# Level weights 0 to 5 in 32-column tiles, placed by ScalarE, with three of eight scaled probabilities on VectorE

## The chip, the cores and the metric

One Trainium2 chip runs the program on its eight NeuronCores, with one launch. Each core has TensorE (PE), VectorE (DVE), ScalarE (ACT), GpSimd (POOL), a queue for transfers (SP) and its own on-chip memory. The metric is the device time in microseconds of the slowest core, as the median of several runs; less is better. No data passes between cores: two cores share one of the four sequences, do the whole attention layer on it and half of its last feed-forward block.

## What is computed

A decoder layer in float32 on x of 4 sequences x 256 tokens x 256 features: a gated-slot attention, an expert layer that chooses by token id, and a mixture of six small experts, each followed by a layer norm over `x + layer(x)`. The change is inside the attention. Cut to what matters of the reference:

```python
q, k, v, w = short_conv(h @ Wq, cq), short_conv(h @ Wk, ck), short_conv(h @ Wv, cv), short_conv(h @ Ww, cv)
g = jax.nn.log_sigmoid(h @ Wf1 @ Wf2)          # 16 heads of 128 columns each
beta = jax.nn.sigmoid(h @ Wb)
def step(carry, xs):                            # over the 256 tokens
    gt = jnp.exp(g_t)
    bw = b_t[:, :, None] * w_t
    Sk = Sk * gt[:, :, None, :] + k_t[..., :, None] * bw[:, :, None, :]
    Sv = Sv * gt[..., None] + bw[..., None] * v_t[:, :, None, :]
    s = jnp.einsum('bhd,bhdm->bhm', q_t, Sk) * SCALE
    a = jax.nn.softmax(s, axis=-1)
    o_t = jnp.einsum('bhm,bhmd->bhd', a, Sv)
```

## The kernel before

The scan over tokens is not run step by step. A token pair (source j, target t) is treated on the level at which both fall in one block of 2, 4, ... 256 tokens and in different halves of it; level l has halves of 2^(l-1) tokens. Slots and features lie on the 128 partitions. On each level the decays from the source to the middle of the block (`q_of`, already times beta and w) and from the middle to the target (`p_of`) are separate products, so the output of token t is a sum over sources of `weight[j, t] * v[j]`, with weight = sum over slots of `q_of[slot, j] * p_of[slot, t] * a[slot, t]`.

The 16 heads are done in four groups of four (`G = 4`, index h; the text calls a group "round 0" to "round 3"). One round holds 4 heads x 256 tokens = 1024 columns, in `NBLK = 8` blocks of 128 tokens. All engines run the same loop over h (`heads(...)`), each with its own queue written out by hand; semaphores are the only links. A round has three parts: the logits (levels 1 to 8: pairs, suffix transposes, level products), the softmax, and the weight part, which is what is changed here. While round h runs, the projections and convolutions of round h+1 are done in 12 pieces that stand between the steps (`piece(i)` on TensorE, `act_tap` and `act_gates` on ScalarE, `dve_taps` on VectorE).

The weight part, in TensorE's order:

- L705 to L710: the diagonal weights (source = target), as eight full 128x128 products `bw_t` x `a_t` into two PSUM banks; only the diagonal of each is of use. The first half starts when VectorE has copied half 0 of the transposed probabilities to `a_t` (`ats[0]`, L1230), the second when ScalarE has copied half 1 (`ats[1]`, L1048).
- piece 8, level 2, piece 9, levels 3, 4, 5, pieces 10 and 11, the sums for the next norms of w (`w_norms`), then levels 1, 6, 7, 8, in `W_ORDER = (2, 3, 4, 5, 1, 6, 7, 8)`; place k in that order is what semaphores count. Levels 2 to 5 are eight products each with 128 stationary and 64 moving columns (L737); level 1 is one sum with a matrix of ones (L547); level 6 is 16 products of 32 x 32 columns and level 7 eight of 64 x 64 (L732); level 8, which crosses blocks, four of 128 x 128 (L741).
- `diagonal(h + 1)` (two 512-column sums), then the output products `wd_t` x `vc_t` and `wx_t` x `vc_t` (L761, L764), which need all weights placed.

GpSimd multiplies the eight `ap_t` = `a_t` x `p_of` (L1484), one a level, in a ring of three buffers; then the beta product of the next round (`w_beta`, L1415). VectorE, after the copy of half 0 and ten convolution taps, sums the numerators (L1244) and puts the weights in place in `wd_t` with predicated copies: two for the diagonal (L1252), one for each of levels 1 to 7 (L1264), with masks of one byte that GpSimd spread over all blocks at the start (L1404). Each level waits for the copy of the one before, since two PSUM banks take turns. ScalarE copies level 8 to `wx_t` (L1054) behind the logarithms of the next norms (L912), then takes their exponentials (L917), on which VectorE's `bw_t` (L1146) and so the next round's levels depend.

An fp32 product shows as two records of PE and two of PEld in the trace: eight products are sixteen records.

## Time and profile before

| | us |
|---|---|
| median of three runs | 318.62 (317.23 to 318.83) |
| the profiled execution | 318.08 |
| its span, first to last instruction, slowest core (7) | 316.3 |
| spans of the eight cores | 312.7 to 316.3 |
| TensorE busy (products) | 290.9 |
| VectorE busy | 217.2 |
| ScalarE busy | 197.0 |
| GpSimd busy | 159.6 |

So 1.8 us of the profiled execution lie outside the span. Rounds 0 to 3 have their weight parts at 74 to 95, 134 to 155, 196 to 218 and 250 to 266 us; from 273 us on come the expert layers. Engines overlap, so busy times don't add up to the span; what counts is what ends last at each wait.

### The profile page before, as it was taken

The page shows a single profiled execution, that of the slowest core. Times are in us where ns is not written, and L with a number is a line of the kernel's source. Part 1 is how long each engine was busy: PE and PEld are TensorE (multiplying, and loading weights), DVE is VectorE, ACT ScalarE, POOL GpSimd, SP SyncE. Part 2 cuts the span into 40 slices and gives each one's busy share as a digit, 9 for nine tenths or more (in the row PEclk, how much of TensorE's full clock was granted, in tenths as well). Part 3 has the DMA queues.
Part 4 walks back from the last instruction along what each step waited for, and adds up shares of the span by engine and source line. Part 5 has one row for each costly group of instructions (what it writes and reads, how often), then busy time and mean ns, then how long its engine had stood idle before and what let it go on. Part 6 is the DMA issues. An engine that isn't in the chain of part 4 may idle for free. (4 is left out here: it accounts for less than half of the span.)

```text
span 316.3 us, 5504 instructions; the slowest of 8 cores (312.7 to 316.3 us)
## 1 busy us (share of the span) xinstructions
PE 290.9 (92%) x1984; PEld 253.6 (80%) x1984; DVE 217.2 (69%) x432; ACT 197.0 (62%) x416; POOL 159.6 (50%) x140
## 2 busy tenths in 40 slices
PE   5999899999988999999899999999989897999694
PEld 5677698988957899897789998968878697788592
DVE  1486698989846898895658989955755653446462
ACT  1388989858667994595688846956894402313060
POOL 0215199555656984174787831747899372000000
PEclk9799999999999999999999999999999899999879
DMA  6958631101011222021030000017410000000000
GB/s 177 309 100 273 227 141 51 62 24 67 35 39 63 67 68 66 15 87 33 2 133 3 1 2 0 0 39 275 127 74 3 0 2 2 0 0 0 2 1 17
DMA packets 6251, 20.47 MB, mean 65 GB/s; under 512 B 832, under 2 KB 1232, under 8 KB 5968
## 3 DMA queue, kind: packets, MB, share of 16 engines
q1 hardware_dynamic: 6224, 20.12, 19.9%
q8 instruction: 16, 0.26, 0.4%
q14 instruction: 11, 0.09, 0.1%
HBM read 19.97 MB, written 0.15 MB: 64 GB/s over the span
## 5 line engine op out<-in xcount | busy, mean ns | idle before, releaser
L1113 DVE SCALAR_TENSOR_TENSOR pre<-j,taps_t,pre 128x255 f32<-128x255 f32 (+2 forms) x192 | 77.9, 472 | 15.5 <-ACT pre L870 15.4
L507 PE MATMUL j<-x_t,wts 128*128 128x256 f32 x256 | 62.2, 387 | 4.7 <-DVE pre L1113 2.4
L507 PEld LDWEIGHTS j<-x_t,wts 128*128 128x128 f32 x256 | 47.3, 192 | 14.2 <-issue 8.7
L1484 POOL TENSOR_TENSOR ap_t<-a_t,lev 128x512 f32<-128x512 f32 x28 | 36.2, 1310 | 40.6 <-ACT a_t L1048 24.9
L1464 POOL TENSOR_TENSOR s_t<-s_t,tm_t 128x512 f32<-128x512 f32 x28 | 35.9, 1284 | 19.4 <-DVE tm_t L1197 19.1
L870 ACT ACTIVATE pre<-j,taps_t 128x256 f32<-128x256 f32 x64 | 26.7, 470 | 22.1 <-PE j L507 22.1
L1264 DVE COPY_PREDICATED wd_t<-msk,t 128x512 f32<-128x512 uint8 (+1 forms) x28 | 25.0, 892 | 17.0 <-PE t L547 7.9
L737 PEld LDWEIGHTS t<-ap_t,lev 128*128 128x128 f32 x256 | 30.4, 195 | 1.9 <-issue 1.5
L737 PE MATMUL t<-ap_t,lev 128*128 128x64 f32 x256 | 30.3, 276 | 1.2 <-DVE wd_t L1264 1.2
L666 PE MATMUL s<-am_t,rt_t 128*128 128x128 f32 x224 | 29.9, 278 | 1.4 <-issue 0.6
L666 PEld LDWEIGHTS s<-am_t,rt_t 128*128 128x128 f32 x224 | 27.2, 192 | 2.6 <-issue 1.0
L1197 DVE TENSOR_TENSOR tm_t<-s,lev 128x512 f32<-128x512 f32 x28 | 19.3, 691 | 12.9 <-PE s L666 12.9
L1497 POOL TENSOR_TENSOR sm<-sm 128x2 f32<-128x2 f32 (+1 forms) x3 | 2.0, 654 | 48.8 <-DVE sm L1310 48.8
L630 PEld LDWEIGHTS m<-pre,ap_t 128*128 128x128 f32 x192 | 24.6, 191 | 1.3 <-issue 0.5
L630 PE MATMUL m<-pre,ap_t 128*128 128x128 f32 x192 | 25.4, 275 | 0.0
L1441 POOL TENSOR_TENSOR lev<-lev 128x512 f32<-128x512 f32 x20 | 24.7, 1234 | 0.0
L1433 POOL TENSOR_TENSOR lev<-lev 128x512 f32<-128x512 f32 x20 | 22.7, 1137 | 3.4 <-ACT lev L981 3.4
L1006 ACT ACTIVATE rt_t<-t 128x512 f32<-128x512 f32 x28 | 16.4, 586 | 9.7 <-PE t L646 9.7
L1014 ACT ACTIVATE a_t<-lev 128x512 f32<-128x512 f32 x24 | 15.4, 642 | 4.2 <-POOL lev L1441 2.7
L1180 DVE TENSOR_TENSOR am_t<-m,cst 128x512 f32<-128x512 f32 x24 | 16.4, 683 | 1.0 <-PE m L630 1.0
L933 ACT ACTIVATE ap_t<-pre 128x512 f32<-128x512 f32 x24 | 15.1, 631 | 2.3 <-PE m L630 2.3
L875 ACT ACTIVATE pre<-pre 128x1024 f32<-128x1024 f32 x16 | 16.2, 1047 | 0.1
(187 smaller groups left out, 563.3 us busy)
## 6 DMA issues: line engine op xcount, KB each, us to landing
wts<-in_w_proj SPq DMA_DIRECT2D x16, 512.0 KB, 4.6
wts<-in_w_mix SPq DMA_DIRECT2D x1, 2259.0 KB, 9.8
wts<-in_w_low SPq DMA_DIRECT2D x8, 256.0 KB, 3.6
beta_b<-beta_scratch SPq DMA_DIRECT2D x4, 512.0 KB, 5.2
wo_t<-in_w_o SPq DMA_DIRECT2D x4, 512.0 KB, 6.2
pre<-in_w_ctx SPq DMA_DIRECT2D x1, 1024.0 KB, 5.8
cst<-in_consts SPq DMA_DIRECT2D x1, 576.0 KB, 10.7
og_t<-in_masks SPq DMA_DIRECT2D x1, 288.0 KB, 9.8
```

The lines of the kernel that those rows point to most:

```text
L507: mm = nc.tensor.matmul(out, wts[:, o:o + P], x_t[:, c * T:(c + 1) * T], start=(c == 0), stop=(c == DC - 1))
L630: mm = nc.tensor.matmul(out[:, b * P:(b + 1) * P], left_stationary(keys, kl_t, b, l), right_of_batch(queries, b, l), start=True, stop=True)
L666: mm = nc.tensor.matmul(out[:, b * P:(b + 1) * P], buf(rt_t, l)[:, b * P:(b + 1) * P], buf(am_t, l)[:, b * P:(b + 1) * P], start=True, sto ...
L737: mm = nc.tensor.matmul(out[:, i * w2:(i + 1) * w2], q_of(par, l)[:, i * P:(i + 1) * P], ap[:, i * w2:(i + 1) * w2], start=True, stop=True)
L870: nc.scalar.activation(pt(par, which)[:, s * T:(s + 1) * T], J[i % 2][:, j * T:(j + 1) * T], ACT.Copy, scale=tap_col(h, s, which, TAPS - 1 ...
L1113: nc.vector.scalar_tensor_tensor(y[:, n:T], J[i % 2][:, j * T:(j + 1) * T - n], tap_col(h, s, which, TAPS - 1 - n), y[:, n:T], ALU.mult, A ...
L1197: nc.vector.tensor_tensor(compact(buf(tm_t, l), l), compact(SP_[l % 2][:, :], l), decay, ALU.mult).then_inc(sms, 1)
L1264: nc.vector.copy_predicated(right(wd_t[rows, :], l), compact(msk[rows, (l - 1) * HALF:l * HALF], l), compact(TP[k % 2][rows, :], l)).then_ ...
L1433: nc.gpsimd.tensor_tensor(halves(p_of(par, l), u)[:, :, 1, :], hp[:, :, 1, :], hp[:, :, 0, u - 1:u].to_broadcast([P, N // (2 * u), u]), AL ...
L1441: nc.gpsimd.tensor_tensor(halves(q_of(par, l), u)[:, :, 0, :], halves(qv, u)[:, :, 0, :], hp[:, :, 1, u - 1:u].to_broadcast([P, N // (2 * ...
L1464: nc.gpsimd.tensor_tensor(dst, dst, src, ALU.add).then_inc(sas, 1)
L1484: nc.gpsimd.tensor_tensor(compact(ap_t[:, k % APS * HALF:(k % APS + 1) * HALF], l), right(a_t[:, :], l), factor, ALU.mult).then_inc(aps, 1)
```

## The change

Everything stays as it was but the weight part and what feeds it.

- The diagonal and levels 1 to 5 pair only tokens of the same 32. They become 32 products each over 32-token tiles (`near_tiles`): 32 stationary columns, and 32 (diagonal) or 16 (levels) moving ones. Tile q of a block writes PSUM partitions 32q to 32q+31, so the results of a level are 128 partitions x 128 columns, not x 512. Level 1 now has products of its own (with `bw_t`) and no longer the sum with ones.
- VectorE selects them into a new small tensor `ws_t` (128 x 256): one multiplication with a diagonal mask and five predicated copies of 128 columns. ScalarE then moves `ws_t` into `wd_t` with four copies of 32 partitions x 256, and level 7 with one. VectorE moves level 6 with two plain copies of 32 partitions.
- VectorE makes the scaled probabilities of places 2, 4 and 6 (levels 3, 5 and 6), GpSimd the other five, in a ring of six buffers.
- The diagonal waits for both halves of `a_t`. The PSUM banks rotate over four (`WB`), so from place 4 on a level waits for the selection three or four places back. `diagonal(h + 1)` waits, between its halves, for ScalarE's copy of level 8.
- The masks come as bytes, already repeated (80 KB, before 288 KB), straight into `msk`; GpSimd's eight mask copies are gone. The constants are 32 columns wider.

```diff
 W_ORDER = (2, 3, 4, 5, 1, 6, 7, 8)
+W_SMALL = 5
+TS = 32
 HALF = N // 2
...
-APS = 3
+APS = 6
+AP_VECTOR = (2, 4, 6)
...
+    ws_t = sbuf("ws_t", NBLK * TS)
...
+    WB = [SP_[0], SP_[1], TP[0], TP[1], SP_[0], SP_[1], TP[0], TP[1], SP_[1]]
...
-        sp.dma_start(og_t[:, 0:M_BLOCK], a["masks"]).then_inc(d_msk, 16)
+        sp.dma_start(msk[:, :], a["masks"]).then_inc(d_msk, 16)
...
         def diagonal(h):
             pe.wait_ge(qks, 2 * h + 1)
             for half in range(2):
+                if half and h > 0:
+                    pe.wait_ge(wxs, h)
                 cols = slice(half * HC, (half + 1) * HC)
                 mm = sum_slots(SP_[half][:, :], qk_t[:, cols])
             mm.then_inc(qkb, 1)
...
-            for half in range(2):
-                pe.wait_ge(ats[half], h + 1)
-                for i in range(4 * half, 4 * half + 4):
-                    mm = nc.tensor.matmul(SP_[half][:, i % 4 * P:(i % 4 + 1) * P], bw_t[:, i * P:(i + 1) * P],
-                                          a_t[:, i * P:(i + 1) * P], start=True, stop=True)
-            mm.then_inc(w_d, 1)
+            def near_tiles(bank, stationary, moving, width):
+                for i in range(NBLK):
+                    for q in range(P // TS):
+                        n = i * (P // TS) + q
+                        mm = nc.tensor.matmul(bank[q * TS:(q + 1) * TS, i * width:(i + 1) * width],
+                                              stationary[:, n * TS:(n + 1) * TS], moving[:, n * width:(n + 1) * width],
+                                              start=True, stop=True)
+                return mm
+
+            pe.wait_ge(ats[0], h + 1)
+            pe.wait_ge(ats[1], h + 1)
+            near_tiles(WB[0], bw_t, a_t, TS).then_inc(w_d, 1)
             piece(2 * T_G)
 
             for k, l in enumerate(W_ORDER, 1):
-                pe.wait_ge(aps, 8 * h + k)
-                if k <= 2:
+                if k in AP_VECTOR:
+                    pe.wait_ge(apv, vector_products(h, k))
+                else:
+                    pe.wait_ge(aps, pool_products(h, k))
+                if k in (2, 3):
                     pe.wait_ge(mxs, 2 * h + 2)
-                else:
-                    pe.wait_ge(wps, 8 * h + k - 1)
-                out = TP[k % 2]
+                elif 4 <= k <= 7:
+                    pe.wait_ge(wsl, 6 * h + k - 3)
+                elif k == 8:
+                    pe.wait_ge(wsl, 6 * h + 6)
+                out = WB[k]
                 ap = ap_t[:, k % APS * HALF:(k % APS + 1) * HALF]
...
-                if l == 1:
-                    mm = sum_slots(out[:, :], ap)
-                    mm.then_inc(w_d, 1)
-                    continue
-
-                if l in (LEVELS - 2, LEVELS - 1):
-                    u = 1 << (l - 1)
+                if l <= W_SMALL:
+                    mm = near_tiles(out, q_of(par, l), ap, TS // 2)
+                elif l == 6:
                     for i in range(NBLK):
-                        for o in range(0, w2, u):
-                            mm = nc.tensor.matmul(out[2 * o:2 * o + u, i * w2 + o:i * w2 + o + u],
-                                                  q_of(par, l)[:, i * P + 2 * o:i * P + 2 * o + u],
-                                                  ap[:, i * w2 + o:i * w2 + o + u], start=True, stop=True)
-                elif l < LEVELS:
+                        for o in range(0, w2, TS):
+                            mm = nc.tensor.matmul(out[2 * o:2 * o + TS, i * TS:(i + 1) * TS],
+                                                  q_of(par, l)[:, i * P + 2 * o:i * P + 2 * o + TS],
+                                                  ap[:, i * w2 + o:i * w2 + o + TS], start=True, stop=True)
+                elif l == 7:
                     for i in range(NBLK):
-                        mm = nc.tensor.matmul(out[:, i * w2:(i + 1) * w2], q_of(par, l)[:, i * P:(i + 1) * P],
+                        mm = nc.tensor.matmul(out[0:w2, i * w2:(i + 1) * w2], q_of(par, l)[:, i * P:i * P + w2],
                                               ap[:, i * w2:(i + 1) * w2], start=True, stop=True)
...
                 diagonal(h + 1)
                 pe.wait_ge(lnr, 2 * h + 4)
 
-            pe.wait_ge(wps, 8 * h + 8)
+            pe.wait_ge(wps, 4 * (h + 1))
+            pe.wait_ge(w6s, 2 * (h + 1))
+            pe.wait_ge(w7s, h + 1)
             pe.wait_ge(wxs, h + 1)
...
                 act_logs(act, h + 1)
+            act.wait_ge(wsl, 6 * h + 6)
+            tiles = lambda x, w: x.rearrange("p (i t) -> p i t", t=w)
+            for q in range(P // TS):
+                rows = slice(q * TS, (q + 1) * TS)
+                nc.scalar.activation(tiles(wd_t[rows, :], P)[:, :, q * TS:(q + 1) * TS],
+                                     tiles(ws_t[rows, :], TS), ACT.Copy).then_inc(wps, 1)
+            act.wait_ge(w_d, 9 * h + 8)
+            nc.scalar.activation(wd_t[0:P // 2, :].rearrange("p (i t) -> p i t", t=P)[:, :, P // 2:P],
+                                 WB[7][0:P // 2, :].rearrange("p (i t) -> p i t", t=P // 2), ACT.Copy).then_inc(w7s, 1)
             act.wait_ge(w_d, 9 * h + 9)
-            nc.scalar.activation(wx_t[:, :], TP[LEVELS % 2][:, :], ACT.Copy).then_inc(wxs, 1)
+            nc.scalar.activation(wx_t[:, :], WB[8][:, :], ACT.Copy).then_inc(wxs, 1)
...
+            def scaled_probs(k):
+                l = W_ORDER[k - 1]
+                nc.vector.tensor_tensor(compact(ap_t[:, k % APS * HALF:(k % APS + 1) * HALF], l), right(a_t[:, :], l),
+                                        p_right(par, l), ALU.mult).then_inc(apv, 1)
...
@@ -1230,7 +1273,12 @@
             nc.vector.tensor_copy(a_t[:, 0:HC], MP[0][:, :]).then_inc(ats[0], 1)
             if not last:
                 dve_taps(dve, h + 1, nxt, CONV_PIECES - 2, range(2, TAPS))
+            dve.wait_ge(ats[0], h + 1)
+            dve.wait_ge(ats[1], h + 1)
+            scaled_probs(2)
+            if not last:
                 dve_taps(dve, h + 1, nxt, CONV_PIECES - 1)
+            scaled_probs(4)
             if last:
                 dve.wait_ge(d_tail[0], 16)
...
             nc.vector.tensor_reduce(zs, a_n[:, :].rearrange("p (i m) -> p i m", m=P), AX.X, ALU.add).then_inc(zrs, 1)
 
+            next_weights(h, 1)
+            if h > 0:
+                dve.wait_ge(wps, 4 * h)
+            tiles = lambda x, w: x.rearrange("p (i t) -> p i t", t=w)
+            nc.vector.tensor_tensor(tiles(ws_t[:, :], TS), tiles(WB[0][:, 0:NBLK * TS], TS),
+                                    diag_mask.unsqueeze(1).to_broadcast([P, NBLK, TS]), ALU.mult).then_inc(wsl, 1)
+
+            dve.wait_ge(zrs, h + 1)
+
+            nc.vector.scalar_tensor_tensor(zz, zs, NORM_EPS, zs, ALU.mult, ALU.mult).then_inc(zzs, 1)
...
-            next_weights(h, 1)
-            for half in range(2):
-                cols = slice(half * HC, (half + 1) * HC)
-
-                cp = nc.vector.copy_predicated(wd_t[:, cols], msk[:, M_DIAG + half * HC:M_DIAG + (half + 1) * HC],
-                                               SP_[half][:, :])
-                if half:
-                    cp.then_inc(wps, 1)
-
-            dve.wait_ge(zrs, h + 1)
-
-            nc.vector.scalar_tensor_tensor(zz, zs, NORM_EPS, zs, ALU.mult, ALU.mult).then_inc(zzs, 1)
-            for k, l in enumerate(W_ORDER[:-1], 1):
-                dve.wait_ge(wps, 8 * h + k)
+                dve.wait_ge(d_msk, 16)
+            for k, l in enumerate(W_ORDER[:W_SMALL], 1):
+                dve.wait_ge(wsl, 6 * h + k)
                 next_weights(h, k + 1)
-                rows = slice(0, P // 2 if l == LEVELS - 1 else P)
-                nc.vector.copy_predicated(right(wd_t[rows, :], l), compact(msk[rows, (l - 1) * HALF:l * HALF], l),
-                                          compact(TP[k % 2][rows, :], l)).then_inc(wps, 1)
+                nc.vector.copy_predicated(right(ws_t[:, :], l), compact(msk[:, (l - 1) * TR:l * TR], l),
+                                          compact(WB[k][:, 0:TR], l)).then_inc(wsl, 1)
+                if k == 2:
+                    scaled_probs(6)
                 if k == 2 and not last:
                     qk_product(h + 1, nxt)
                 if k == 4 and not last:
                     qk1_product(h + 1, nxt)
+            next_weights(h, 7)
+            for o in range(0, P, 2 * TS):
+                rows = slice(o, o + TS)
+                nc.vector.tensor_copy(tiles(wd_t[rows, :], P)[:, :, o + TS:o + 2 * TS],
+                                      tiles(WB[6][rows, 0:NBLK * TS], TS)).then_inc(w6s, 1)
             if not last:
                 first_logits(h + 1, nxt)
...
-
-        def spread_mask(l):
-            w = M_RIGHT if l < LEVELS else P
-            src = og_t[:, (l - 1) * M_RIGHT:(l - 1) * M_RIGHT + w]
-            nc.gpsimd.tensor_copy(msk[:, (l - 1) * HALF:(l - 1) * HALF + NBLK * w].rearrange("p (i t) -> p i t", t=w),
-                                  src.unsqueeze(1).to_broadcast([P, NBLK, w])).then_inc(mks, 1)
-
-        for l in range(1, LEVELS - 2):
-            spread_mask(l)
-
...
-                if is_first(h):
-                    spread_mask(l + 1)
...
             for k, l in enumerate(W_ORDER, 1):
+                if k in AP_VECTOR:
+                    continue
                 if k > APS:
                     pool.wait_ge(w_d, 9 * h + k - APS + 1)
-                factor = compact(bwg_t[:, :], 1) if l == 1 else p_right(par, l)
```

## Rows read from the trace of the kernel before

**Rows 1.** The page, its first part: busy time, share and instructions of each engine.
```profile
PE 290.9 (92%) x1984; PEld 253.6 (80%) x1984; DVE 217.2 (69%) x432; ACT 197.0 (62%) x416; POOL 159.6 (50%) x140
```
**Rows 2.** Windows: start:end, length, each engine's busy us (records), granted clock, DMA share.
```profile
74.00:95.30 21.30, 19.93 (x164) 16.51 (x164) 15.12 (x23) 15.73 (x23) 13.70 (x10) 1.00 0.17 58
134.00:155.50 21.50, 20.13 (x165) 16.62 (x165) 15.32 (x24) 15.73 (x23) 13.71 (x10) 1.00 0.16 50
249.50:252.50 3.00, 3.00 (x17) 3.00 (x18) 2.13 (x4) 0.60 (x1) 1.97 (x2) 0.60 0.00 0
```
**Rows 3.** Timeline, round 1's weight part, TensorE: start, length, engine, line, operation, records.
```profile
134.33 2.02 PE L709 MATMUL s<-a_t,bw_t 128*128 128x128 f32 x16
136.19 1.03 PE L511 MATMUL j<-f_t,wts 128*128 128x256 f32 x4
138.79 1.08 PE L511 MATMUL j<-f_t,wts 128*128 128x256 f32 x4
142.01 3.76 PE L737 MATMUL t<-ap_t,lev 128*128 128x64 f32 x32 [0.41 <-DVE wd_t L1264]
145.60 1.95 PE L511 MATMUL j<-g_t,wts 128*128 128x256 f32 x8
147.38 1.88 PE L547 MATMUL m<-rt_t,ones_f 128*128 128x512 f32 x4
150.05 0.59 PEld L732 LDWEIGHTS t<-ap_t,lev 128*32 128x32 f32 x32 [0.76 <-issue]
151.69 1.12 PE L732 MATMUL t<-ap_t,lev 128*64 128x64 f32 x16 [0.94 <-DVE wd_t L1264]
152.73 0.97 PEld L741 LDWEIGHTS t<-ap_t,lev 128*128 128x128 f32 x8
155.45 0.61 PE L761 MATMUL m<-vc_t,wd_t 128*128 128x128 f32 x4
```
**Rows 4.** The same timeline: ScalarE, GpSimd and VectorE around it.
```profile
134.10 4.03 DVE L1113 SCALAR_TENSOR_TENSOR pre<-j,taps_t,pre 128x254 f32<-128x254 f32 x10
134.34 0.60 ACT L1048 ACTIVATE a_t<-m 128x512 f32<-128x512 f32 x1 [0.42 <-PE m L700]
135.08 5.24 POOL L1484 TENSOR_TENSOR ap_t<-a_t,lev 128x512 f32<-128x512 f32 x4 [6.53 <-ACT a_t L1048]
150.58 1.27 ACT L912 ACTIVATE rt_t<-m,sm 128x512 f32<-128x512 f32 x2
151.43 2.35 POOL L1415 TENSOR_TENSOR pre<-pre,beta_b 128x1024 f32<-128x1024 f32 x1
154.42 1.14 ACT L917 ACTIVATE rt_t<-rt_t 128x512 f32<-128x512 f32 x2
```
**Rows 5.** The same timeline: VectorE and GpSimd with two SBUF inputs each at one time.
```profile
145.84 1.27 POOL L1484 TENSOR_TENSOR ap_t<-a_t,lev 128x512 f32<-128x512 f32 x1 [0.51 <-PE t L737]
146.50 1.16 DVE L1138 TENSOR_TENSOR qk_t<-pre 128x512 f32<-128x512 f32 x1
```
**Rows 6.** Groups by shape: busy us, mean ns of one, idle before (first L1138: min/median/max).
```profile
L1138 DVE TENSOR_TENSOR qk_t<-pre x4: 684/1161/1170, 34.2 to 208.5; 128x512 f32<-128x512 f32 x4
L1264 DVE COPY_PREDICATED wd_t<-msk,t 128x512 f32<-128x512 uint8 x24 | 22.1, 920 | 14.6 <-PE t L547 7.9 <-PE t L737 6.4
L1319 DVE TENSOR_TENSOR tm_t<-m,pre 128x256 f32<-128x256 f32 x2 | 0.8, 424 | 2.3 <-PE m L813 2.3
L1244 DVE TENSOR_REDUCE sm<-am_t 128x8 f32<-128x1024 f32 x4 | 4.8, 1209 | 0.0
L995 ACT ACTIVATE lev<-lev 128x256 f32<-128x256 f32 x4 | 1.7, 413 | 0.0
L1054 ACT ACTIVATE wx_t<-t 128x512 f32<-128x512 f32 x4 | 2.4, 597 | 20.9 <-PE t L741 20.9
```
**Rows 7.** Timeline, round 3's weight part.
```profile
249.68 0.89 DVE L1239 SCALAR_TENSOR_TENSOR f_t<-g_t,f_t 128x256 f32<-128x256 int32 x2
249.79 0.60 ACT L1048 ACTIVATE a_t<-m 128x512 f32<-128x512 f32 x1 [0.42 <-PE m L700]
265.80 0.68 PE L761 MATMUL m<-vc_t,wd_t 128*128 128x128 f32 x4 [0.78 <-ACT wx_t L1054]
```

41 lines of the change are left out of this document (24 added, 17 removed).

## The prediction

> **What bounds the kernel now.** I read the page first [rows 1]: TensorE is busy 290.9 of 316.3 us, nobody else above 217. Then the windows by stage [rows 2]: in round 1's weight part TensorE is busy 20.13 of 21.50 us at the full granted clock, the others 13 to 17. Then the timeline of that part [rows 3, 4], where the order of the queue can be seen. Its holes on TensorE are few: 0.41 us ahead of level 4 and 0.94 us ahead of level 7, both for VectorE's predicated copy. So the part is bound by TensorE, and only what shortens its queue, or the chain that ends it, counts. The chain that ends it: sums for the norms (147.38 to 149.26), ScalarE's logarithms (to 151.85), and, in parallel, levels 1, 6, 7, 8, then the copy of level 8, then the output products at 155.45. Round 0 has the same records and the same busy times within 0.3 us in its window [rows 2], and round 2 the same code, so I work round 1 out and take it three times. In round 3 there are no pieces between the steps [rows 7].
>
> **A set of 32 small products.** The row nearest is level 6 (two tiles of 32 columns taking turns): 32 records in 0.59 us, 18 ns each [rows 3]. A near set has 64 records, so 2 x 0.59 = 1.18 us if the spacing stays. Level 7, with one tile of 64, has 16 records in 1.12 us, 70 ns each [rows 3]; half the columns and two tiles side by side make 17.5 ns of that, which is what level 6 shows, so the spacing seems to be each tile's own load, shared among tiles. Four tiles would halve it: 0.59 us for a set. Between 0.59 and 1.18 I take the middle, 0.89 us, since four tiles are new but the row explains itself by tiles. Before, levels 4 and 5 took 3.76 us together, 1.88 each, the diagonal 2.02 us, level 1 about 1 us (half of the four-record sums, 1.88) [rows 3]. On paper TensorE thus loses 1.1 + 4 x 1.0 + 0.1 = 5.2 us of work a round. Most of it can't be had, as follows.
>
> A change between tiles and the whole array costs something too: the loads of level 6 don't start ahead of the end of the sums in front of them (0.76 us of idle loads), and those of level 8 start at 152.73, when level 7's products end at 152.81 [rows 3]. I put 0.1 us on each of the changes that lie on the chain.
>
> **The start of the part.** The diagonal now waits for ScalarE's half of `a_t`, which is ready at 134.34 + 0.60 = 134.94 [rows 4], so it starts at 135.05 instead of 134.33 [rows 3] and ends at 135.9; piece 8 comes at about 136.0 (before 136.19), level 2 at 137.1, done by 138.1. GpSimd's first product is there at 136.39. So far 0.9 us are won.
>
> **VectorE's products, and what is queued behind them.** Two SBUF inputs on VectorE and a GpSimd instruction don't run together: `qk_t` starts at 146.50 while GpSimd's product runs from 145.84 to 147.11, and ends at 147.66 [rows 5]; alone it takes 0.68 us [rows 6]. It thus waited for the end of the other. VectorE's product costs 0.68 us plus such a wait. Ten taps take 4.03 us, 0.40 each [rows 4]. After four of them, at 135.7, VectorE asks for product 2 with GpSimd in its first product (from 135.08, 1.31 each, four in 5.24 [rows 4]); it runs from 136.39 to 137.07. Behind it are six taps, to 139.5, and for these piece 9 waits (it refills their PSUM bank): piece 9 moves from 138.79 to 139.6, so the 0.9 us won are lost again. Product 4 waits for a GpSimd instruction again and ends at 140.4; then come the sum of the numerators, 1.21 us, and the diagonal's selection, 0.42 us by a row of 256 columns [rows 6]: 142.0. Level 5 waits for that.
>
> Piece 9 ends at 140.5 (0.92 us between starts), then levels 3, 4 and 5 with 0.89 each and one change: 143.3. Before, level 5 ended at 145.6. Pieces 10 and 11 take 1.78 us, the sums 1.88 [rows 3], with a change 0.1: the sums end at 147.1 instead of 149.26.
>
> **What ends the part.** ScalarE's table load and logarithms take 151.85 - 149.26 = 2.6 us behind the sums [rows 3, 4]: 149.7. Meanwhile TensorE does levels 1, 6, 7 and 8 (0.9, 0.6, 1.1, 1.0 with changes) to about 150.9. VectorE: a small instruction with two SBUF inputs is held to the end of GpSimd's last product (143.0), product 6 to the end of `w_beta` (2.35 us [rows 4], 145.5) and done at 146.2; the two query-key products 1.2 and 0.7; small copies of 128 columns at 0.3 to 0.5 each (a quarter of the columns of the 0.92 us row [rows 6]). The fifth selection is at about 149.2, so it hides just behind the logarithms. Then ScalarE, and this is new on the path: four copies of 32 partitions x 256 at 0.41 (the 256-column row), level 7 and level 8 at 0.60 each [rows 6]: 2.85 us, 152.55. The second half of `diagonal(h + 1)` waits for that, 0.45 us and 0.1 of latency: output products at 153.1, before 155.45. **2.35 us** a round. With 1.18 us a set it is 153.9 and 1.55 us; with 0.59 it is VectorE's fifth selection (149.2) that ends last, and 152.65, 2.8 us. The exponentials (1.14 us [rows 4]) and `bw_t` move by nearly the same, and from there the next round is bound by TensorE, so the shift is kept.
>
> **Round 3.** `a_t` is ready at 250.39, the output products start at 265.80 [rows 7]. Without pieces the set of small products is no longer what is late. VectorE does two products, three token instructions (two of them 0.89 us [rows 7]), the 1.21 us sum and the selection before level 5 may start. If each of these with two inputs waits out one GpSimd product, the selection is at 259.5, and 1.2 + 1.2 + 0.6 + 1.1 + 1.1 us of levels and 0.6 of copy follow: 265.2, a gain of 0.6. If the token instructions go in one stretch the selection is at 257.1 and the gain 3.0. I take the middle, 1.8: no row tells them apart. Level 8's copy again ends the part, not ScalarE's placing.
>
> **Costed at nothing.** GpSimd's mask copies ran while it had no other work or ahead of a beta product bound by its transfer; the smaller mask transfer frees the queue by under a microsecond where TensorE waits for taps. The doubled number of records of TensorE is fetched in the background; if that shows, it is as "issue" inside a near set. From round 3's outputs on nothing changes.
>
> **Sum.** 3 x 2.35 + 1.8 = 8.9 us of the profiled execution's 318.08: 309.2. That execution lies 0.5 below the median of the runs, so **309.7**. The unknown costs alone reach from 3 x 2.8 + 3.0 = 11.4 (307.2) to 3 x 1.55 + 0.6 = 5.3 (313.4).
>
> **Rivals.** (a) *VectorE is passed over.* When GpSimd has its next product queued, VectorE's may wait not for one but for all that may run. GpSimd can do four in a row (to 140.32) before its fifth needs a result of level 3, which needs VectorE's own product. Then product 2 ends at 141.0, the taps at 143.4, piece 9 runs at 143.5, level 5 ends at 147.2, the sums at 151.0 instead of 149.26, and output products come 1.5 us later than before: 3 x 1.5 + 1 for round 3 = 5.5, **324**. It turns to a loss from two further instructions of 1.31 us waited out, as 2.35 us are then spent. For it: GpSimd's four products follow each other with no gap [rows 4]. Against: `qk_t` got its turn right at the end of one [rows 5], but nothing was queued there. The Trainium skill, SBUF — State Buffer, section "SBUF: two separate sides", says that whichever of the two starts first has the shared ports for its whole instruction. By that rule the trace agrees for one instruction [rows 5]; who has the next turn no row here shows.
>
> (b) *Small products have a floor of their own.* One tile alone would have 35 ns a record (half of level 7's 70), two side by side have 18 [rows 3]. If four tiles with twice the records in a row do worse than two, half way back to one tile, a record costs 26 ns and a set 1.7 us: levels 3 to 5 end at 145.9, the sums at 149.7, the output products come at 155.6, nothing won in a round, nor in round 3: **318**, no change. Against it stands level 6, which keeps 18 ns through 32 records [rows 3], so I give it little. The Trainium skill, TensorE: Matmul & The Clock Gate, section "Wait — 56ns, not 53.3ns?", has a floor of some 25 ns from start to start however small the product, which would make it so; the row of level 6 is already below it.
>
> (c) *The clock.* In round 3 TensorE had 0.60 of its clock in 249.5 to 252.5 [rows 2], after stalls in the softmax. If the new stall ahead of level 5 (up to 3 us) brings the lower level back at the output products and the projection behind them, some 5 us of work take up to twice as long: **314**, with the rest as forecast.
>
> **Chances.** Forecast 0.72 (its own range 307.2 to 313.4), (a) 0.10, (b) 0.07, (c) 0.06, other mishaps 0.05. The range of 8 in 10 takes in (c) and some of the unknown, 306.5 to 316.5; (a) and (b) stay out. A measurement of this kernel can tell about 0.5%, 1.6 us, from no change: faster 0.82, same 0.07, slower 0.11.
>
> **What would show it.** Right: near sets of 64 records in 0.6 to 1.2 us; product 2 of VectorE 0.7 to 1.4 us long, ending when no GpSimd product runs; piece 9 waiting for taps; ScalarE's six copies in a row just ahead of the output products, which start 18.0 to 18.9 us after the old start of the diagonal (before 21.1) in rounds 0 to 2. Wrong: GpSimd's first four products unbroken with VectorE in one long product beside them (a); sets of 1.7 us (b); a granted clock under 0.9 from 256 us on (c). The forecast also falls if the next round doesn't keep the shift, with a new hole on TensorE before its level 2.

## The result, and the profile after

The changed kernel takes 319.81 us (median of 20 runs, 317.66 to 323.18), the kernel before 318.71 us (20 runs beside them): a ratio of 1.0037, interval 1.0020 to 1.0053. The forecast of 309.7 us (306.5 to 316.5) missed: no gain, rather a loss of 0.4%. The ratios here compare runs in which the cores of both halves of the chip ran alike, while medians are of all runs; where no ratio is given, too few such runs were had.

The page of the profiled execution (318.15 us), its first line, TensorE's, and what the instruction queue moved:

```profile
span 316.4 us, 7926 instructions; the slowest of 8 cores (312.3 to 316.4 us)
...
PE 273.6 (86%) x3192; PEld 233.9 (74%) x3192; DVE 218.2 (69%) x440; ACT 205.6 (65%) x436; POOL 144.7 (46%) x120
...
q8 instruction: 25, 0.41, 0.5%
```

TensorE's work did shrink, from 290.9 [rows 1] to 273.6 us, and the span did not. The instructions grew from 5504 to 7926, and the packets of the queue q8, which carries instructions, from 16 to 25. With 0.41 MB in 25 packets one has 16 KB. The 2 x 3192 records of TensorE are 24.9 times 256, the 2 x 1984 before 15.5 times: one packet seems to be 256 of TensorE's instructions.

The timeline of TensorE in round 1 on the slowest core (5), which answers to [rows 3]:

```profile
137.36 0.75 PE L730 MATMUL s<-a_t,bw_t 128*32 128x32 f32 x64 [0.78 <-ACT a_t L1077]
138.17 1.10 PE L529 MATMUL j<-f_t,wts 128*128 128x256 f32 x4
139.20 0.42 PE L730 MATMUL s<-ap_t,lev 128*32 128x16 f32 x26
140.69 0.52 PE L730 MATMUL s<-ap_t,lev 128*32 128x16 f32 x38 [1.07 <-issue]
141.91 1.10 PE L529 MATMUL j<-f_t,wts 128*128 128x256 f32 x4 [0.69 <-DVE pre L1151]
142.94 0.97 PE L730 MATMUL t<-ap_t,lev 128*32 128x16 f32 x84
145.67 0.56 PE L730 MATMUL t<-ap_t,lev 128*32 128x16 f32 x44 [1.77 <-issue]
146.16 0.72 PE L730 MATMUL s<-ap_t,lev 128*32 128x16 f32 x64
146.81 1.99 PE L529 MATMUL j<-g_t,wts 128*128 128x256 f32 x8
148.64 1.88 PE L565 MATMUL m<-rt_t,ones_f 128*128 128x512 f32 x4
```

A near set takes 0.75 us, less than the 0.89 taken. But twice TensorE stands still in the middle of a set, with nothing that it waits for but "issue". The same records stand behind such holes on nearly every core: record 63 of level 5 in round 0, 26 of level 2 and 84 of levels 3 and 4 in round 1, 30 and 88 in round 2. From 26 to 84 lie 38 + 4 + 84 = 126 records, 252 instructions with their weight loads.

Round 0, around its hole, and the windows of that stretch (each line: from and to, length, busy time of PE, PEld, DVE, ACT and POOL, granted clock, DMA share, GB/s):

```profile
79.20 1.79 PE L529 MATMUL j<-f_t,wts 128*128 128x256 f32 x4 [1.99 <-DVE pre L1151]
80.92 1.91 PE L730 MATMUL t<-ap_t,lev 128*32 128x16 f32 x128
82.64 0.79 PE L730 MATMUL s<-ap_t,lev 128*32 128x16 f32 x63
85.70 0.18 PE L730 MATMUL s<-ap_t,lev 128*32 128x16 f32 x1 [2.27 <-issue]
85.83 3.32 PE L529 MATMUL j<-g_t,wts 128*128 128x256 f32 x8
88.94 2.27 PE L565 MATMUL m<-rt_t,ones_f 128*128 128x512 f32 x4
```

```profile
84.00:87.00 3.00, 1.30 (x5) 1.02 (x5) 3.00 (x1) 0.00 (x0) 2.11 (x1) 0.88 0.01 3
87.00:90.00 3.00, 3.00 (x8) 2.02 (x7) 1.28 (x4) 1.66 (x4) 0.00 (x0) 0.55 0.02 5
```

One record of level 5 comes 2.27 us late, the clock is granted at 0.55 afterwards (1.00 in the kernel before), and the pieces of g take 3.32 us where round 1 needs 1.99. The clock was also low ahead of the hole (0.74 and 0.69 in 78 to 81 and 81 to 84 us, where the kernel before has 1.00): behind the wait of 1.99 us for its taps, piece 9 takes 1.79 us for 1.10.

Round 3, VectorE and then TensorE, to hold against [rows 7]:

```profile
250.63 2.60 DVE L1240 TENSOR_TENSOR ap_t<-a_t,lev 128x512 f32<-128x512 f32 x2 [1.04 <-ACT a_t L1077]
253.16 1.36 DVE L1284 TENSOR_SCALAR f_t<-g_t 128x256 f32<-128x256 int32 x1
254.56 3.01 DVE L1287 SCALAR_TENSOR_TENSOR f_t<-g_t,f_t 128x256 f32<-128x256 int32 x2
...
258.62 0.41 DVE L1298 TENSOR_TENSOR ws_t<-s,cst 128x256 f32<-128x256 f32 x1
```

```profile
259.18 1.06 PE L730 MATMUL s<-ap_t,lev 128*32 128x16 f32 x64 [3.68 <-DVE ws_t L1298]
```

```profile
250.00:253.00 3.00, 1.35 (x84) 1.25 (x88) 2.37 (x2) 0.53 (x1) 2.33 (x2) 0.52 0.02 5
```

The token instructions took 0.28 us and, two of them together, 0.89; now 1.36 and 3.01. The granted clock was 0.52 in 250 to 253 us already, ahead of the wait of 3.68 us, and 0.50 from 253 to 262, and the set takes 1.06 us.

How long a weight part is, from the start of ScalarE's copy of `a_t` to the first output product, as the median over the eight cores:

| kernel | round 0 | 1 | 2 | 3 | sum |
|---|---|---|---|---|---|
| before | 21.11 | 21.11 | 21.11 | 15.57 | 78.9 |
| changed | 23.01 | 20.20 | 19.91 | 15.95 | 79.1 |
| 64-column tiles (experiment 3) | 19.34 | 19.34 | 19.34 | 17.92 | 75.9 |
| 64 columns, round 3 on GpSimd (experiment 7) | 19.34 | 19.34 | 19.34 | 13.11 | 71.1 |

Between the parts next to nothing moved (39.1, 40.9 and 32.3 us before and after), so the next rounds keep a shift.

### The profile page after: what moved, and what is told of

Its sections match the earlier page's. It is cut to its first block and busy times, and to the rows that moved or that the text cites. A ratio compares the mean times of both kernels' runs of the same rounds, so it can differ in the third digit from the quotient of the medians.

```text
span 316.4 us, 7926 instructions; the slowest of 8 cores (312.3 to 316.4 us)
## 1 busy us (share of the span) xinstructions
PE 273.6 (86%) x3192; PEld 233.9 (74%) x3192; DVE 218.2 (69%) x440; ACT 205.6 (65%) x436; POOL 144.7 (46%) x120
## 5 line engine op out<-in xcount | busy, mean ns | idle before, releaser
L1522 POOL TENSOR_TENSOR ap_t<-a_t,lev 128x512 f32<-128x512 f32 x16 | 25.1, 1582 | 26.6 <-ACT a_t L1077 25.5
L650 PE MATMUL m<-pre,ap_t 128*128 128x128 f32 x192 | 25.4, 275 | 0.0
L1455 POOL TENSOR_TENSOR pre<-pre,beta_b 128x1024 f32<-128x1024 f32 x4 | 9.9, 2470 | 22.5 <-DMA beta_b<-beta_scratch 22.5
L1240 DVE TENSOR_TENSOR ap_t<-a_t,lev 128x512 f32<-128x512 f32 x12 | 16.5, 1383 | 1.0 <-ACT a_t L1077 1.0
L962 ACT ACTIVATE ap_t<-pre 128x512 f32<-128x512 f32 x24 | 15.1, 628 | 2.3 <-PE m L650 2.3
L1184 DVE TENSOR_TENSOR bw_t<-pre,rt_t 128x1024 f32<-128x1024 f32 x4 | 4.9, 1226 | 15.1 <-ACT rt_t L946 15.1
```

What stands on the lines that cost most here:

```text
L650: mm = nc.tensor.matmul(out[:, b * P:(b + 1) * P], left_stationary(keys, kl_t, b, l), right_of_batch(queries, b, l), start=True, stop=True)
L1240: nc.vector.tensor_tensor(compact(ap_t[:, k % APS * HALF:(k % APS + 1) * HALF], l), right(a_t[:, :], l), p_right(par, l), ALU.mult).then_i ...
L1522: nc.gpsimd.tensor_tensor(compact(ap_t[:, k % APS * HALF:(k % APS + 1) * HALF], l), right(a_t[:, :], l), p_right(par, l), ALU.mult).then_i ...
```

## The experiments

My theory after the traces: TensorE executes the small records faster than its instructions arrive; the holes cost their length, and where they are long also the clock. The rivals: VectorE's share of the products or the ring of six; the small tiles by themselves; the clock alone.

**1. VectorE's share, the ring, and the holes' place.** All products back on GpSimd in the changed kernel:

```diff
-AP_VECTOR = (2, 4, 6)
+AP_VECTOR = ()
```

> The changed kernel with all eight scaled probabilities back on GpSimd, in the ring of six buffers. In the changed kernel VectorE's products took 1.38 us on average (alone 0.68) and GpSimd's 1.58 (before 1.31), and in round 3 level 5 waited 3.7 us for the diagonal's selection, behind two VectorE products and three token instructions, each held by a GpSimd product. Theory 'shared inputs': without VectorE's products piece 9 starts about 1.4 us earlier in rounds 0 to 2, and round 3's output products come 2 to 3 us earlier, together 2 to 6 us off the changed kernel: 314 to 318 us. Rival 'TensorE's supply and clock': the holes named issue inside the near sets stay where they are and so does the clock of 0.50 in round 3; the time stays within 1 us of the changed kernel's 319.8.

322.18 us (before beside it 320.12), ratio 1.0019, 0.9981 to 1.0056, and not the 314 to 318 of the theory. The holes stand at the same records, and a further one in level 5 of round 3. The parts are 21.45, 19.66, 19.67 and 15.84 us by the medians, 2.5 us less in all than in the changed kernel, but in round 0 the cores lie between 19.69 and 24.51, and the slowest core decides. VectorE's share doesn't make the loss, and without it the time is the same within what these runs can tell.

The kernel before with six buffers:

```diff
-APS = 3
+APS = 6
```

> The kernel before with the ring of six buffers alone, everything else as it was. GpSimd may run six products ahead. In the kernel before TensorE waited 0.94 us a round for the predicated copy of level 6 and hardly for GpSimd. Theory: worth under 0.5 us, 318.2 to 318.9; rival, that the ring itself is a gain or a loss (GpSimd without gaps holds VectorE's two-input instructions longer): over 1 us either way.

335.0 us, ratio 1.0443 (1.0394 to 1.0493): the loss that the rival had left open, and a large one. Its TensorE in round 0:

```profile
85.89 5.01 PE L737 MATMUL t<-ap_t,lev 128*128 128x64 f32 x32 [1.35 <-DVE wd_t L1264]
90.68 3.73 PE L511 MATMUL j<-g_t,wts 128*128 128x256 f32 x8
```

GpSimd, no longer stopped by a full ring, works without gaps, and VectorE's short instruction L1259 takes 1.18 us (0.36 in round 3 of the kernel before). So the selection is late, TensorE waits 1.35 us, and its clock goes from 1.00 to 0.86 in 86 to 89 us and 0.50 in 89 to 95: the two levels take 5.01 us for 3.76 [rows 3], the pieces 3.73. The parts are 25.4, 25.4, 26.9 and 15.1 us.

With VectorE's three products added to that (product 2 behind piece 8's taps, 4 behind piece 9's, 6 behind the second selection):

> The kernel before with the ring of six and VectorE's three products (places 2, 4, 6), full-width products and predicated copies as before. Theory 'shared inputs': VectorE gets some 3 x 1.4 us more work a round in front of the copies on which TensorE waits, and the taps for piece 9 come 1.4 us later; slower by 1 to 2 us a round, so 322 to 327. Rival (VectorE had room, 69% busy): within 1 us of 318.7.

349.0 us, ratio 1.0861 (1.0804 to 1.0918), far over the 322 to 327 expected. In round 0 the pair of levels takes 6.96 us behind a wait of 1.49 us for GpSimd, at a clock of 0.50 to 0.52. In the old tiling the two other parts of the change, put in one after the other, are losses, by delay and by the clock; with the small tiles neither costs anything like it.

Ten further records (20 with their weight loads) in the warming products at the start of the changed kernel:

```diff
-        keep_warm(9, ones_f[:, :], J[1])
+        keep_warm(14, ones_f[:, :], J[1])
```

> The changed kernel with five more products of ones in the warm-up at the start (20 instructions of TensorE, 10 records of products), where TensorE waits for weights anyway. In the changed kernel the holes named issue stand at the same record on all eight cores: behind record 63 of level 5's set in round 0, 26 of level 2's and 84 of levels 3 and 4 in round 1, 30 and 88 in round 2. Theory 'instruction supply' (a block of a fixed number of instructions must arrive): each hole moves ahead by ten records, to 53, 16, 74, 20 and 78. Rival (a wait for data or for a bank, or a switch of tiles): the holes stay at their records. Time within 1 us of the changed kernel.

```profile
82.00 0.63 PE L730 MATMUL s<-ap_t,lev 128*32 128x16 f32 x53
85.17 0.40 PE L730 MATMUL s<-ap_t,lev 128*32 128x16 f32 x11 [2.55 <-issue]
```

Behind record 53 instead of 63, on all eight cores. In round 2 two cores have a hole behind record 20 instead of 30 (and core 4 a short one, 0.24 us, behind 78 instead of 88). In round 1 none over 0.5 us is left, and in round 3 one of 1.0 to 1.6 us stands inside level 6 on every core. So a hole's place is counted in instructions from the start of the program; no operand, bank or other engine moves it so. Whether the count makes TensorE wait at its place is another matter: the ten records took round 1 from 20.20 to 19.67 us and round 3 from 15.95 to 18.02. The one run took 322.63 us.

Round 1 without holes also shows what lies behind them. TensorE has level 5 done at 144.45 us and must then wait for ScalarE (core 4):

```profile
145.86 1.97 PE L529 MATMUL j<-g_t,wts 128*128 128x256 f32 x8 [1.41 <-ACT pre L913]
```

The trace also has the time of every 16 KB packet of q8. In the changed kernel all 37 idle times of over 0.5 us that are named issue inside small products, on the eight cores, end 1.3 to 1.6 us behind the end of such a packet: on core 5 one runs from 142.85 to 144.12 us, and the record behind the hole starts at 145.67. So TensorE waits for its instructions there.

**2. The supply by itself.** The kernel before, with 320 products of 32 x 16 columns in one row near its end:

```diff
         keep_warm(12, out=TP[0])
+        for i in range(320):
+            q = i % 4 * 32
+            nc.tensor.matmul(TP[0][q:q + 32, 0:16], ident[:, q:q + 32], ident[:, 0:16], start=True, stop=True)
```

> Edit: the kernel before, with 320 small products (stationary of 32 columns, 16 columns moving, 640 records, 1280 instructions of TensorE) in one row behind the warming products of the end; nothing waits within the row. Theory A (the supply of instructions is slower than the array on small tiles): the records come in groups of about 128, each group ended by an idle time named issue, one group and its hole take 4.2 to 5.0 us, and the 640 records take 21 to 25 us (about 36 ns a record). Rival B (the array's own rate): 640 records at 10.5 ns, 6.7 us without holes.

```profile
280.57 1.90 PE L790 MATMUL t<-cst 128*32 128x16 f32 x205
284.87 1.90 PE L790 MATMUL t<-cst 128*32 128x16 f32 x128 [2.40 <-issue]
288.88 1.91 PE L790 MATMUL t<-cst 128*32 128x16 f32 x128 [2.10 <-issue]
292.60 1.91 PE L790 MATMUL t<-cst 128*32 128x16 f32 x128 [1.82 <-issue]
296.33 0.93 PE L790 MATMUL t<-cst 128*32 128x16 f32 x51 [1.82 <-issue]
```

Groups of exactly 128 records, 256 instructions, one every 3.7 to 4.0 us: 29 to 31 ns a record, of which the array is busy 15. The row takes 16.7 us, less than the 21 to 25 expected and 2.5 times the rival's 6.7, and the one run 337.67 us (before 319.85). Here too each of the 32 holes on the eight cores ends 1.3 to 1.6 us behind the end of a packet. The Trainium skill, Runtime: NRT & Kernel Launch, section "Instruction fetch mechanics", has instructions fetched in blocks of 256, the next while the current one runs. By that rule the trace agrees in the size of a block; the same section calls the fetch hidden, and here it is not.

**3. Fewer, larger records.** The changed kernel with tiles of 64 columns. A set is 32 records, level 6 becomes one of the sets, and ScalarE places two blocks of 64 rows:

```diff
-W_SMALL = 5
-TS = 32
+W_SMALL = 6
+TS = 64
...
-                elif l == 6:
...
-            for o in range(0, P, 2 * TS):
-                rows = slice(o, o + TS)
-                nc.vector.tensor_copy(tiles(wd_t[rows, :], P)[:, :, o + TS:o + 2 * TS],
...
```

> Edit: the changed kernel with near tiles of 64 columns in place of 32: a set is then 16 products (32 records) in place of 32 (64 records), level 6 is one of the sets, and ScalarE places two blocks of 64 rows in place of four of 32. That is some 190 records fewer in each round. Theory A (the instruction supply sets the holes: some 256 instructions of TensorE in 4.2 to 5.0 us, whatever they are): with half the records a round no hole of over 0.5 us stands inside a set, rounds 1 and 2 each gain 1.5 to 2.8 us and round 0 up to 2.3 us against the changed kernel, less some 0.3 us for wider selections and copies; about 313 to 315. Rival B (the holes come from the products or from the banks themselves): holes of the same length stay inside the sets, and the time stays within 1 us of the changed kernel's.

316.08 us (before 319.85), ratio 0.9880 (0.9850 to 0.9910), against the changed kernel's 1.0037. There is no hole over 0.5 us in any set on any core, and the parts of rounds 0 to 2 last 19.34 us on every core. Round 0, core 3:

```profile
82.50 2.06 PE L729 MATMUL t<-ap_t,lev 128*64 128x32 f32 x64
84.38 1.10 PE L729 MATMUL s<-ap_t,lev 128*64 128x32 f32 x32
85.86 1.97 PE L528 MATMUL j<-g_t,wts 128*128 128x256 f32 x8 [0.37 <-ACT pre L905]
```

A set takes longer, 1.10 us for 0.75, but at 34 ns a record it doesn't outrun a supply of 29 to 31. Rounds 1 and 2 gained 0.9 and 0.6 us where 1.5 to 2.8 were expected, round 0 3.7. Not all of that need be the holes, as this edit also shortens ScalarE's placing (two copies in 1.28 us for four in 1.71), and round 1 without holes took 19.67 us in tiles of 32 (above), where the wait for ScalarE is 1.41 us and here, core 3, 0.37. Round 3 got worse, 17.92 us, with 1.93 us a set at a clock of 0.50. That was left to explain.

**4. The clock by itself.** The changed kernel with products of 512 columns in TensorE's waits: two behind level 2 in round 0, in round 3 one behind the diagonal and four ahead of level 5.

```diff
+            def filler(count):
+                for _ in range(count):
+                    nc.tensor.matmul(MP[0][:, :], ones_f[:, :], x_t[:, 0:HC], start=True, stop=True)
```

> Edit: the changed kernel, with products of 128 x 128 by 512 columns (two records of some 0.43 us each, 0.86 us in all, written to a free bank that the next product overwrites) put into waits of TensorE: two behind level 2's set in round 0, one behind the diagonal's set and four ahead of level 5's set in round 3. Theory A (the granted clock is a cost of its own: TensorE's small records and its waits let it fall to 0.55 to 0.88 in round 0 and to 0.50 in round 3): in round 0 the pieces of g go back from 3.32 to about 1.95 us and the sums from 2.27 to 1.9; in round 3 the sets from 259 on go from 1.06 to 0.75 us and the products of O stand 1.5 to 2 us earlier; the run is 2 to 4 us faster than the changed kernel (about 316). Rival B (the clock falls, but something else is late anyway: the selection by VectorE or the supply of instructions): clock up, time within 1 us of the changed kernel. Either way the holes named issue stand a few records earlier, since 8 or so further records lie ahead of them in round 0.

The two fastest of its four runs took 323.36 and 323.56 us (median 328.87), the kernel before beside them 319.85: 1.1% more, where the changed kernel has 0.4% more. Neither a gain of 2 to 4 us nor, as the rival had it, a time within 1 us. Core 0, the slowest:

```profile
85.45 0.30 PE L734 MATMUL s<-ap_t,lev 128*32 128x16 f32 x5 [2.67 <-issue]
85.68 3.78 PE L529 MATMUL j<-g_t,wts 128*128 128x256 f32 x8
...
262.87 0.63 PE L767 MATMUL t<-ap_t,lev 128*32 128x32 f32 x26
265.39 0.32 PE L767 MATMUL t<-ap_t,lev 128*32 128x32 f32 x6 [1.89 <-issue]
265.63 1.97 PE L772 MATMUL t<-ap_t,lev 128*64 128x64 f32 x16
```

In round 0 the waits ahead of level 5 were filled and the clock was 1.00 until the hole, and 0.50 behind it (windows 85 to 91): on this core it fell within the hole, and a filler can't stand in a hole, being queued behind it. On core 3 the same hole of 2.67 us left the clock at 1.00, and round 0's part took 21.09 us for core 0's 24.00. So a hole of this length can bring the clock down and doesn't always. In round 3 the clock of core 0 was kept at 1.00 to 265 us, but a hole of 1.89 us then came late, and the part was 17.3 us long by the median. The parts of core 0 add up to 83.2 us, where the changed kernel's slowest core has 79.6. Theory A fell: fillers alone don't get this loss back.

**5. Who should make the products, once the holes are gone.** 64 columns, all on GpSimd:

> Edit: as the kernel with tiles of 64 columns, and all eight scaled probabilities on GpSimd again (ring of six buffers). Theory A (the supply of instructions was the main loss, and VectorE's share of the products is worth about what it costs, as the two kernels with 32 columns differed by under 1 us): within 1.5 us of the 64-column kernel. Rival B (with the holes gone the small products wait for GpSimd, which makes one product in 1.3 us): 2 to 4 us slower than the 64-column kernel, with TensorE's waits ahead of the sets released by GpSimd.

315.19 us, ratio 0.9839 (0.9799 to 0.9879), with parts of 20.19, 19.35, 20.75 and 13.1 us. That is within 1.5 us of experiment 3, as theory A said. Round 3 gained 4.8 us, while in rounds 0 to 2 some cores had 21.03 for 19.34 us. In round 3 the token instructions take 0.28 and 0.89 us again and the first selection stands at 251.53, 2.0 us behind the start of the diagonal's set, where the changed kernel has 7.9 (258.62 - 250.68).

**6. The ring and the tiles.** The same with a ring of three, and the small tiles of 32 columns alone (all on GpSimd, ring of three), on one chip:

> Edit: the kernel with tiles of 64 columns and all products on GpSimd, ring of three buffers in place of six. Theory A (the ring of six hurts as it did in the kernel before, by letting GpSimd work without gaps beside VectorE): 1 to 3 us faster, 312 to 314, with VectorE's short instruction L1291 back from 0.57 to 0.15 us and no wait of 1.69 us for ScalarE ahead of the pieces of g. Rival B (with small products TensorE frees the buffers early, so that GpSimd hardly waits in a ring of three either): within 0.5 us of 315.2.

> Edit: the changed kernel with all products on GpSimd and a ring of three: the small tiles alone, without the two other parts of the change. Theory A (the supply of instructions is the loss that the small tiles bring by themselves): holes at the same records as in the changed kernel (behind record 63 of level 5 in round 0, 26 and 84 in round 1, 30 and 88 in round 2), time 317 to 322, at least 2 us over the kernel with tiles of 64 columns and the same ring. Rival B (the holes come with six buffers or with VectorE's products): no holes, 313 to 315.

319.16 and 324.08 us, where the kernel before took 322.47 (medians). With 64 columns the parts are 20.98, 19.35, 19.35 and 13.09 us, together 72.8, where six buffers have 73.4 (experiment 5) and 72.8 (measured again, below): by the parts the ring doesn't matter with tiles of 64. With 32 columns they are 21.3, 21.35, 21.2 and 15.2 us, as much in all as in the kernel before, and on the slowest core the holes are where they were, with two more, of 1.79 us in round 0 and 1.71 us in round 3:

```profile
87.34 0.18 PE L730 MATMUL s<-ap_t,lev 128*32 128x16 f32 x1 [1.44 <-issue]
140.93 0.52 PE L730 MATMUL s<-ap_t,lev 128*32 128x16 f32 x38 [1.34 <-issue]
144.80 0.56 PE L730 MATMUL t<-ap_t,lev 128*32 128x16 f32 x44 [1.39 <-issue]
```

**7. VectorE in rounds 0 to 2 only.** In round 3 GpSimd makes all eight; 64 columns:

```diff
-                if k in AP_VECTOR:
+                if k in AP_VECTOR and not last:
```

> Edit: the kernel with tiles of 64 columns, with VectorE's three products in rounds 0 to 2 and all eight on GpSimd in round 3. Theory A (VectorE's products pay in rounds 0 to 2, where they bring the weight part to 19.34 us on all cores against 19.34 to 21.03 with GpSimd alone; in round 3 they cost, since they bring the token comparisons of VectorE, 1.2 us of work, against GpSimd's products, where they take 4.4 us, and so the first selection comes 3.3 us later): weight parts of 19.34 three times and 13.1 once, 1 to 3 us faster than the kernel with all on GpSimd (315.2), so 312 to 314. Rival B (the slower rounds of that kernel fell on cores by chance and the round 3 gain is given back behind it): within 0.5 us of 315.2.

315.84 us on the chip of experiment 6 (before 322.47). Measured again beside its partner of experiment 5 on another chip:

> Edit: none against the kernel with tiles of 64 columns and round 3 on GpSimd; it is measured anew beside the kernel with all rounds on GpSimd, on one chip. Theory A (VectorE's products pay in rounds 0 to 2 and cost in round 3): 1 to 3 us faster than that kernel, 2.0 to 2.8% faster than the kernel before. Rival B (the rounds of the other kernel that were 1.7 us longer do not lie on the path of the slowest core): within 0.5 us.

> Edit: none against the kernel with tiles of 64 columns and all products on GpSimd. Theory A: weight parts of 21.03 us on some cores in rounds 0 to 2 and of 13.1 in round 3, 1.6% faster than the kernel before. Rival B: all weight parts 19.34 us, and the time that of its partner in this job.

312.78 us, ratio **0.9722** (0.9677 to 0.9766), the partner 316.19 us, 0.9838 (0.9780 to 0.9896), before 321.15 us. Core 2 of the faster in round 3, TensorE:

```profile
244.55 1.97 PE L729 MATMUL s<-a_t,bw_t 128*64 128x64 f32 x32 [0.78 <-ACT a_t L1069]
246.29 1.64 PE L729 MATMUL s<-ap_t,lev 128*64 128x32 f32 x32
247.75 2.05 PE L729 MATMUL t<-ap_t,lev 128*64 128x32 f32 x64
```

The selection isn't late, TensorE doesn't wait, and the clock comes back within the second set. The slowest core (0) is another matter:

```profile
249.00:252.00 3.00, 3.00 (x60) 3.00 (x60) 1.18 (x3) 0.00 (x0) 3.00 (x3) 0.50 0.02 5
```

There the clock stays at 0.50 up to 258 us, though TensorE is busy without a gap, and the part takes 16.56 us for 13.1; one core of experiment 5 and one of experiment 6 show the same. Nothing here says why. By the medians the parts are 7.8 us shorter than before, the measured gain is 8.4 us.

**8. The same in the tiles of 32.**

> Edit: the changed kernel (tiles of 32 columns), with round 3's products all on GpSimd. Theory A (in round 3 VectorE's products bring the token comparisons against GpSimd's and so delay the first selection, and the wait of 3.7 us ahead of level 5's set leaves the clock at one half): the first selection stands about 2 to 3 us after the diagonal's set in place of 7 us, the clock is back at 1.00 by the end of the sets, the weight part of round 3 falls from 15.95 to 13 to 14.5 us, the run is 1.5 to 3 us faster than the changed kernel (0.995 to 0.999 of the kernel before). The holes of rounds 0 to 2 stay at the same records. Rival B (the clock of round 3 falls by the small records themselves): clock 0.50 up to 262 in round 3 again, weight part over 15 us.

323.42 us, ratio 1.0074 (1.0032 to 1.0117). Round 3 on the slowest core (2):

```profile
255.34 1.06 PE L730 MATMUL s<-ap_t,lev 128*32 128x16 f32 x64 [0.49 <-POOL ap_t L1522]
...
259.04 0.77 PE L730 MATMUL s<-ap_t,lev 128*32 128x16 f32 x41 [0.18 <-POOL ap_t L1522]
261.18 0.50 PE L730 MATMUL s<-ap_t,lev 128*32 128x16 f32 x21 [1.37 <-issue]
```

The wait of 3.7 us for the selection is gone, as theory A said, but neither the part of 13 to 14.5 us nor the gain came. A hole of 1.37 us stands in the same level 5, the clock stays at 0.50 up to 265 us, and the part is 15.58 us by the median (14.85 to 16.53). So rival B's numbers came, though not its reason: on nearly every core of this kernel and of the changed one (0.52 in 250 to 253 us), and on four cores of the kernel before, the clock falls about when ScalarE copies `a_t`, ahead of the first small record. In tiles of 64 taking VectorE's products out of round 3 is worth 4.8 us; in tiles of 32 it is worth 0.4. What keeps the clock down there, the holes, the small records or something else, isn't settled: no run took the holes of round 3 from the 32-column tiles, and the slow core of experiment 7 has neither holes nor waits.

## Why the prediction was wrong

The step that failed stands under "Costed at nothing": "The doubled number of records of TensorE is fetched in the background; if that shows, it is as 'issue' inside a near set." The term was put at nothing, and it showed just there: single holes are 1.1 to 2.6 us long. The parts were to be 8.9 us shorter and are 0.2 us longer. With 18.76 us forecast for each of rounds 0 to 2 and 13.8 for round 3, they are too long by 4.2, 1.4, 1.2 and 2.2 us, 9.0 in all. Not all of that is the supply, as the points below show.

- **Start of the part, VectorE's products, taps: right.** In round 1 piece 9 was forecast 5.26 us behind the start of ScalarE's copy of `a_t` and came after 5.29 (141.91 against 136.62). VectorE got its turn behind one GpSimd instruction each time (L1240 took 1.38 us on average, 0.68 alone), so rival (a) is refuted.
- **A near set: right in its range, better than taken** (0.75 us; 0.59 to 1.18). Rival (b) is refuted for the array, though its number of 26 ns a record is near what the supply gives: the floor is there, one stage earlier.
- **Level 5's end: wrong.** Forecast 8.96 us behind the copy's start, measured 146.88 - 136.62 = 10.26. The hole of 1.77 us inside levels 3 and 4 is the difference, less 0.14 us for each of three sets. Its twin of 1.07 us cost nothing, as piece 9 waited for its taps anyway.
- **Pieces 10 and 11: a wait that the forecast hadn't.** It lets them follow level 5 at once. Where no hole stands in round 1 (ten records more, experiment 1), level 5 ends early enough, 8.3 us behind the copy's start, but the pieces wait 1.41 us for ScalarE (L913) and start after 9.7, and the part takes 19.67 us, 0.9 over the forecast. So of round 1's 1.4 us too much the holes cost 0.5, and with a perfect supply a round would have won some 1.4 us in place of 2.35 (an estimate from this round).
- **ScalarE's placing at the end: right.** From the end of the sums to the output products 6.3 us, forecast 6.0.
- **Round 0 as round 1: wrong.** Equal records and busy times of the old kernel didn't make the rounds equal, since a block boundary falls one record ahead of the end of level 5 in round 0. On core 5 the part is 4.8 us too long (4.2 by the median): the hole (2.27 us), behind it the pieces of g (1.3 more than in round 1) and the sums (0.4 more), and ahead of it piece 9 and levels 3 and 4 at the low clock (1.2 more), less 0.4 for faster sets. So 2.9 us of it are the clock. Core 6 shows what the hole costs without the clock behind it: pieces of g in 1.97 us, and a part of 21.19 us for core 5's 23.60. The forecast had the wait for piece 9's taps and put no price on the clock behind it.
- **Round 3: the selection right (between the two cases), what follows wrong.** The selection ended 9.1 us behind the start of ScalarE's copy (259.03 - 249.94), the two cases have 9.7 and 7.3. From there to the output products it took 6.9 us, forecast 5.8 (with each of two sets at 1.2 us, the upper price). The clock was at one half before the stall already (0.52 in 250 to 253 us) and stayed there up to the last levels. Rival (c) had such a loss, but behind the stall and the weights: the output products ran at 1.00, and the levels themselves took 1.06 for 0.75 us each. I had given (c) 0.06, though the row in [rows 2] with 0.60 showed a low clock at that very place. And 0.4 of the 2.2 us is the base: I took the gain off the slowest core's 16.01 us, where the median core has 15.57.
- **The other side.** All three costs that I allowed a set, 0.59, 0.89 and 1.18 us, were estimates of the array alone. Any forecast of a stream of short records needs a second price, what they cost to be brought.

## What to carry to other kernels

Count TensorE's instructions, not only its columns: here a record of a small product cheaper than about 30 ns runs ahead of its supply, and one record in 128 can then be late, on the spot where the count puts it. Tiles twice as large with half the records were slower on the array (1.10 against 0.75 us a set) and 1.6% faster in the kernel, 0.4 us a round of it perhaps by fewer copies. Give each wait ahead of dense TensorE work a second price, since the half clock behind it can cost nearly as much again (1.7 us behind the 2.3 of round 0, on seven of eight cores); and where another engine takes over work from GpSimd, check each round, since a share that pays in three rounds cost 4.8 us in the fourth (tiles of 64).

## What was not expected of the hardware

- TensorE's supply: a block of 256 instructions in 3.7 to 4.0 us in the row of small products, and holes of up to 3.03 us in the kernel (round 0 of the changed kernel with all products on GpSimd, core 5).
- Two tiles of 64 columns side by side take 34 ns a record with 32 columns moving. Level 7, one such tile with 64 moving, has 70 [rows 3], so two tiles take half. The columns moving hardly count: the diagonal's set, with twice as many moving, takes 1.15 us for 1.10 to 1.13 in tiles of 64 and 0.75 for 0.74 in tiles of 32. By the same rule four tiles of 32 columns would take a quarter of 35 ns, 9 (an estimate); 0.75 us for 64 records is 12.
- Single waits of TensorE of 1.3 to 2.7 us were followed by a granted clock of 0.50 to 0.59: for the selection in the ring of six, for GpSimd's product with three on VectorE, behind the holes of round 0 and, with the wide products, of round 3. Behind the holes of 1.07 and 1.77 us in round 1 of the changed kernel's core 5 it was not so (the pieces of g took 1.99 us), nor behind the 2.02 us on its core 6 in round 0 and the 2.67 us on core 3 with the wide products. The length of the wait alone doesn't tell.
